# An adaLN block on eight cores: the second chunk's norm rows sent through GpSimd's DMA queue, and the last scaled tile split ahead of the norm

## The diff under test

Chunk 1's row store and the load that spreads it are issued by GpSimd, with two semaphores of their own, ahead of the loads of modulation steps 39 to 42; ScalarE no longer issues or awaits them. On ScalarE `hi(1, 3)` comes right behind `md_evict(33)`, and `prep_hi(2, 6)` (the last prepared weight tile) behind `md_evict(34)`. On VectorE `lo(1, 3)`, `prep_lo(2, 6)` and `traw(1, 3)` now come ahead of `apply(1, 0)` and `apply(1, 1)`. The loads of token tiles stay where they are.

```diff
...
 
         s_c3 = sem("s_c3")
         s_c4 = sem("s_c4")
+        s_e3 = sem("s_e3")
+        s_e4 = sem("s_e4")
         s_vr = sem("s_vr")
         s_sd = sem("s_sd")
         s_rs = sem("s_rs")
...
                 gp.dma_start(out=mr_of(l), in_=mr_d[l % 2].partition_broadcast(128)
                              ).then_inc(s_b4, 16)
 
+            def spread_second():
+
+                gp.wait_ge(s_rs, 2)
+                gp.dma_start(out=mr_d[1].rearrange("j (p i) -> p j i", i=4),
+                             in_=NT[:]).then_inc(s_e3, 16)
+                gp.wait_ge(s_e3, 16)
+                gp.dma_start(out=mr_of(1), in_=mr_d[1].partition_broadcast(128)
+                             ).then_inc(s_e4, 16)
+
             def add_x(n, i):
                 k = SEQ[n][1]
                 if i == 2:
...
                 mod_load(u)
             for n, (t, k) in enumerate(SEQ):
                 if n == 1:
+                    spread_second()
                     for u in range(39, 43):
                         mod_load(u)
                 if n == 2:
...
                 b = q % 2
                 if i == 0:
                     if l < 2:
-                        ve.wait_ge(s_c4, 16 * (l + 1))
+                        ve.wait_ge((s_c4, s_e4)[l], 16)
                     else:
                         ve.wait_ge(s_b4, 16 * (l - 1))
                 if of_x(l):
...
                     scan(n - 1, 3)
                 if t == 3 and pt == 1:
                     scan(n - 1, 1)
+                lo(n, 3)
                 if n == 1:
                     prep_lo(2, 6)
+                traw(n, 3)
+                if n == 1:
                     apply(lp, 0)
                     apply(lp, 1)
-
-                lo(n, 3)
-                traw(n, 3)
                 if t == 3 and pt == 1:
                     scan(n - 1, 3)
                 if n == 0:
...
                 if L == 4 * K and K:
                     sc.wait_ge(s_rs, 2 * K - 2 if K > 1 else 1)
                     if K < 3:
-                        sc.wait_ge(s_c3, 16 * K)
+                        sc.wait_ge((s_c3, s_e3)[K - 1], 16)
                     else:
                         sc.wait_ge(s_b3, 16 * (2 * K - 4))
                 sc.wait_ge(s_xt[XT_SEM[L]], 16 * XT_SEM[:L + 1].count(XT_SEM[L]))
...
                 if n == 1:
                     tokens(1, 1, 1, 1)
                     sqrt(1)
-                    spread_store(1)
-                    prep_hi(2, 6)
                 if n == 2:
                     md_evict(40)
                 if pt == 2:
...
                     copies(n, CP2, 2, 4)
                 elif n == 1:
                     md_evict(33)
-                    spread_load(1)
-                    for u in range(34, 37):
+                    hi(n, 3)
+                    md_evict(34)
+                    prep_hi(2, 6)
+                    for u in range(35, 37):
                         md_evict(u)
                     copies(n, CP2, 0, 1)
                     md_evict(37)
                     copies(n, CP2, 1, 2)
                     md_evict(38)
                     copies(n, CP2, 2, 4)
-                    hi(n, 3)
                 elif n == 2:
                     copies(n, CP2, 0, 1)
                     md_evict(42)
```

## The program it belongs to

```python
mod = (_silu(c) @ wmod).reshape(16, 6, 1, -1)
sa, ca, ga, sb, cb, gb = (mod[:, i] for i in range(6))
ga, gb = (2 * (g >= 0) - 1) * jnp.maximum(jnp.abs(g), 0.25)      # each of the two
h = _layernorm(x) * (1 + ca) + sa                                # x is (16, 4096, 1024) f32
h = h @ w_in.T + b_in
h = scan over tokens: state = sigmoid(a) * state + b * h
x = x + ga * (h @ w_out.T + b_out)
h = _layernorm(x) * (1 + cb) + sb
x = x + gb * jnp.tanh(((h @ weight) @ aux_weight1) @ aux_weight2 + bias)
```

## Baseline

| | before |
|---|---|
| median time | 1998.64 us |
| time of the profiled execution | 2000.91 us |
| its span on the slowest core, and the range of all cores | 1998.6 us (1990.9 to 1998.6) |
| TensorE matmuls busy | 1962.9 us (98%) |
| VectorE, ScalarE, GpSimd busy | 1523.0, 1219.2, 91.5 us |
| chunk 1's row store on ScalarE's queue: issued, to landing | at 296.62 us, 13.9 us |
| chunk 1's load of the rows on ScalarE's queue: issued, to landing | at 310.58 us, 10.9 us |
| chunk 0's row store on ScalarE's queue: issued, to landing | at 121.1 us, 22.6 us |
| granted TensorE clock, 311.7 to 317.8 us | 0.57 |
| granted TensorE clock, 333.4 to 337.9 us | 0.56 |
| granted TensorE clock, 317.8 to 328.3 us and 337.9 to 345.7 us | 1.00 |
| one block of a product at full clock (starts at 337.97 and 340.56 us) | 2.59 us |

### Its profile

How to read it: one execution, slowest core, us unless ns; L and a number is a source line. 1 busy time by engine, 2 the same in 40 slices (tenths; PEclk the granted TensorE clock), 3 DMA queues, 4 the chain that set the end, 5 groups by cost and what they waited for, 6 DMA issues and landing times.

```text
span 1998.6 us, 27829 instructions; the slowest of 8 cores (1990.9 to 1998.6 us)
## 1 busy us (share of the span) xinstructions
PE 1962.9 (98%) x9952; PEld 904.7 (45%) x9952; DVE 1523.0 (76%) x1139; ACT 1219.2 (61%) x1481; POOL 91.5 (5%) x136
## 2 busy tenths in 40 slices
PE   7999997999999999999999999999999999999998
PEld 3455543444444444444444444444444444444443
DVE  4628896778588976888588958897688958888873
ACT  5645764546865576547755676558755775435484
POOL 0001000000000000000000000000000000000000
PEclk9999998999999999999999999999999999999999
DMA  9999997855697658865786569774886569636577
GB/s 303 335 292 292 278 319 195 263 195 187 168 229 233 217 165 211 247 216 174 184 232 224 196 173 216 225 253 149 199 244 214 198 168 222 209 106 187 195 170 165
DMA packets 65429, 432.00 MB, mean 216 GB/s; under 512 B 8720, under 2 KB 8944, under 8 KB 16400
## 3 DMA queue, kind: packets, MB, share of 16 engines
q1 hardware_dynamic: 46512, 330.47, 51.5%
q0 software_dynamic: 17440, 97.64, 21.5%
q10 hardware_dynamic: 1344, 2.11, 0.4%
HBM read 340.94 MB, written 89.26 MB: 215 GB/s over the span
## 4 chain that ended last, share of the span: by engine, by line
PE 95%; DMA 2%; DVE 1%; ACT 1%; issue 1%; ACTq 0%; DVEq 0%; SPq 0%; POOLq 0%
PE z L607 17%; PE z L609 17%; PE z L612 17%; PE w L607 14%; PE w L609 13%; PE w L612 13%; PE w L629 1%; DMA mr_d<-NT 1%; DMA XR<-wmod 1%; DVE YB L864 0%; PE z L650 0%; PE w L679 0%; PE z L652 0%; PE z L629 0%; PE z L654 0%
## 5 line engine op out<-in xcount | busy, mean ns | idle before, releaser
L607 PE MATMUL z<-OR,WR 128*128 128x512 bf16 x1632 | 619.8, 380 | 6.9 <-ACT SV L1268 5.3
L609 PE MATMUL z<-OR,WR 128*128 128x512 bf16 x1632 | 619.5, 380 | 0.0
L607 PE MATMUL w<-OR,WR 128*128 128x512 bf16 x1280 | 486.4, 380 | 1.1 <-ACT MRW L1222 1.1
L609 PE MATMUL w<-OR,WR 128*128 128x512 bf16 x1280 | 486.1, 380 | 0.0
L612 PE MATMUL z<-OR,WR 128*128 128x512 bf16 x1632 | 419.1, 379 | 0.0
L612 PE MATMUL w<-OR,WR 128*128 128x512 bf16 x1280 | 328.6, 379 | 0.0
L607 PEld LDWEIGHTS z<-OR,WR 128*128 128x128 bf16 x1632 | 159.8, 98 | 203.8 <-issue 15.5
L612 PEld LDWEIGHTS z<-OR,WR 128*128 128x128 bf16 x1632 | 159.8, 98 | 193.1 <-issue 0.8
L609 PEld LDWEIGHTS z<-OR,WR 128*128 128x128 bf16 x1632 | 159.9, 98 | 189.0 <-issue 0.8
L607 PEld LDWEIGHTS w<-OR,WR 128*128 128x128 bf16 x1280 | 125.5, 98 | 154.7 <-issue 7.3
L612 PEld LDWEIGHTS w<-OR,WR 128*128 128x128 bf16 x1280 | 125.4, 98 | 151.4 <-issue 0.8
(11 more groups left out here) (186 smaller groups left out, 2078.5 us busy)
## 6 DMA issues: line engine op xcount, KB each, us to landing
WR<-ws_d SPq DMA_DIRECT2D x168, 1024.0 KB, 7.2
XA<-x SPq DMA_DIRECT2D x32, 1024.0 KB, 14.2
SQ<-xt SPq DMA_DIRECT2D x28, 1024.0 KB, 7.4
out<-XC SPq DMA_DIRECT2D x28, 1024.0 KB, 10.9
out<-XC POOLq DMA_DIRECT2D x28, 1024.0 KB, 13.9
XC<-x POOLq DMA_DIRECT2D x21, 1024.0 KB, 11.5
SS<-mr_d POOLq DMA_DIRECT2D x14, 1024.0 KB, 5.6
XR<-wmod POOLq DMA_DIRECT2D x24, 512.0 KB, 11.4
```

Of the source, the lines that this page charges most:

```text
L607: te.matmul(ps[:], WR[:, wslot, 0, kk, c], OR[:, oslot, 0, kk, :], start=(first and kk == 0), stop=False, skip_group_check=True)
L609: te.matmul(ps[:], WR[:, wslot, 0, kk, c], OR[:, oslot, 1, kk, :], start=False, stop=False, skip_group_check=True)
```

## Measured

Change in run time: -0.49%.

The changed kernel takes 0.9951 of the time before, with a 95% interval of 0.9927 to 0.9975: 9.8 us less. Its profiled execution took 1988.59 us beside 2000.91 us before. Its slowest core is core 6 with a span of 1986.6 us; before, it was core 0 with 1998.6 us. Some executions of every kernel here are much slower, with the cores of one die at a lower granted clock (two of four of the changed kernel: 2296.02 and 2345.61 us, at 0.83 to 0.86), and the ratios leave them out.

The account below looks back on a forecast made before the run. TensorE was taken to bound the kernel; one product won, four blocks of 2.59 us, 10.4 us off 1998.8 us, with the remaining waits and low clock unchanged, gave 1988.5 us, range 1983 to 1994.5.

Parts of the forecast that it names:

- the spread would get no shorter: Chunk 1's row store and load through GpSimd's queue: 13.36 and 9.7 us, against 13.9 and 10.9 us before.
- the start of the later product goes by the rows: Product 4's `lo` stands behind `apply`, done near 333.1 us; TensorE begins product 4 at 333.4 us instead of product 3.
- both waits would go: TensorE's waits of 8.38 us for a modulation eviction and 5.12 us at product 3's start are both taken off.
- only one product's worth be won: Product 4 instead of product 3 begins at 333.4 us, winning four blocks of 2.59 us, 10.4 us; other waits stay.
- what stands around product 4: TensorE waits about 6 us at product 4, with the low clock behind that wait as before.
- VectorE has less to do behind the norm, so nothing later should eat this: On VectorE, one `lo` and one `traw` less behind the norm, so nothing later should eat the 10.4 us won.

## Afterwards

### Why the prediction was right

**The main cause.** In one multiplication near 300 us, made of products 0 to 6, TensorE's product 3 was kept back by the rows of mean and rstd that are stored to DRAM and spread to all partitions, and the change lets one more product run before they are needed. Before, VectorE's half of product 3's operand split (`lo`) stood behind two `apply` of the norm, which waited for the rows until 321.60 us, and product 3 started at 333.44 us. After, that half is done near 305.6 us. The rows come at 321.87 us, as late as before, but now it is product 4 that starts at 333.72 us. A product is 10.4 us; 9.8 us were measured, with an interval of about 5 us to either side. With VectorE's order alone put back the kernel took 0.9999 of the time before, with product 3 again 11.86 us behind the rows.

**That the spread would get no shorter held on average, and not quite on the slowest core.** From the store's issue to `apply` it took 22.4 us before and 22.7 us after, as means of the eight cores. But the range was 20.1 to 25.7 us before and 22.0 to 23.1 us after, and on the slowest core it went from 25.0 to 23.0 us: 13.9 and 10.9 us for store and load through ScalarE's queue, 9.1 and 13.1 us through GpSimd's. The gain is not mainly a faster queue: with the rows on GpSimd's queue and only VectorE's order put back it was gone.

**That the start of the later product goes by the rows held.** The distance from the rows' arrival to the product behind them was 11.84 us before, 11.85 after, 11.86 with VectorE's order put back, 11.85 with the store made twice, where the rows came at 341.11 us and the time was 0.9997 of before. With no spread at all the time was 0.9908 of before, so the rows' transfers still cost the changed kernel about 8.6 us.

**That both waits would go (8.38 us for the modulation eviction, 5.12 us at product 3), and only one product's worth be won, held, and it needed both engines' parts.** With the transfers back on ScalarE's queue and VectorE's new order kept, the kernel took 0.999 of the time before (interval 0.998 to 1.0001). ScalarE stood 19.0 us behind the store on the slowest core and TensorE 15.6 us behind ScalarE. The rows landed near 328.1 us there, and by the distance of 11.85 us they would have let a product start near 340.0 us; product 3 came to its turn at 341.43 us, so the new order had nothing to win. On cores with a store of 9 to 10 us it won 6 to 7 us. With ScalarE's half of product 3's operand split, `hi(1, 3)`, alone put back behind the copies the kernel took 0.9968, since VectorE could not make its half until 326.03 us and the norm had to start behind that split, `prep_lo` and `traw`; of the gain this part is the smaller one, about 3.4 us.

**The step that missed: what stands around product 4.** The forecast was a wait of TensorE of about 6 us there, low clock behind it, and nothing lost later. Measured on the slowest core were 1.81 us, full clock (granted 1.00 from 334 to 345 us), and 1.54 us at product 5 for VectorE's eviction, which starts at 344.67 us behind the last `apply`. The 4 us missing from the first wait had been spent ahead of it: this core reached the stretch 1.8 us later, and product 2 waited 2.51 us for its weight tile, which I had not looked for. From product 0 to product 5 the slowest core needed 12.3 us less than before. That is 10.4 us for the product, 1.9 us for the low clock that product 3 had run into before (12.3 us long) and product 4 did not, and 1.5 us for rows that came earlier, counted from the start of product 0, less 1.5 us for the new wait at product 5. The forecast had only the first of these four. That the others came to no more than 1.9 us is in part luck, and the ratio, with its 5 us to either side, could not have told them.

The sum survived because the start of product 4 is a maximum, of TensorE's own arrival and the rows plus 11.85 us; what delays the first and not the second costs nothing. The low clock behind product 4's start hardly counted either. On core 0 the wait at product 4 was 3.71 us and the clock fell to 0.68 (333.4 to 337.8 us), on core 2 it was 3.32 us and the clock stayed at 1.00, and yet product 5 started 23.9 and 23.7 us behind the rows: core 2 waited 1.32 us for VectorE's eviction and core 0 did not.

**"VectorE has less to do behind the norm, so nothing later should eat this" was wrong in its second half.** VectorE gets to the eviction for product 5 4.1 us earlier than before (344.67 against 348.80 us), but TensorE wants the bank 12.0 us earlier: at 344.1 us, 10.4 us behind the start of product 4, instead of 356.10 us. Before, the first part of that eviction was over 6.6 us ahead of product 5, and that slack no longer suffices; the rest is the wait of 1.5 us. On core 0, where product 4 ran at the low clock, the same eviction cost nothing.

### What to carry to other kernels

When a late input holds one engine, look for the operand work of the next product that stands behind it in another engine's order without needing it: pulling it ahead wins up to that product's whole length, even though the input comes no earlier. Check that each engine in the chain is free for it, since here VectorE's new order without the freed ScalarE gave 0.999, and the freed ScalarE without the new order 0.9999. Look at every core: the gain is that of the slowest, and here it hung on how long one small store took there. And sum a stretch as the maximum of two chains, not as a list of waits: a wait ahead of the point where they meet is worth nothing until the other chain is shortened.

### What the runs showed of the hardware

An 8 KB store in pieces of 16 bytes was slow and uneven. Through ScalarE's queue, the store and the step to the load's issue took 7.5 to 17.8 us on the eight cores before, and up to 19.4 us with the transfers put back. Through GpSimd's queue it took 7.6 to 11.4 us in the two runs of the changed kernel, up to 15.0 us for the second store where it was made twice, and 12.4 to 16.8 us for the same store of later chunks where the load waited for it. The row stores of the other norm, as large but in pieces of 512 bytes, took 2.3 to 6.0 us to the next issue, from 403 us to the end of both kernels; the one at 638.66 us took 2.40 us. The Trainium skill ("DMA: Bandwidth & Descriptors", "Anatomy of one DMA") puts a transfer's fixed cost at about 2 us, mostly the wait for the write's receipt. The shortest of these stores agree with that total; no run here shows how it divides. The Trainium skill also says, under "Queues, rings and completion order", that each DMA engine takes turns between the queues it has work for, packet by packet. No run here shows the turns; the DMA engines were busy for 0.96 of the time from 303 to 318 us before. Whether the load of the engines or the store's many short pieces cost the 7 to 19 us stays open: the stores in longer pieces fell where the engines were busy for 0.02 to 0.62 of the time, the later ones in short pieces where it was 0.67 to 0.93, and the short pieces may be part of that load.

A shorter store did not bring the rows forward by as much. On the slowest cores of four runs store and load took 13.9 + 10.9, 9.1 + 13.1, 10.8 + 15.7 and 19.3 + 5.8 us. Over the eight cores before, the step from the store's issue to the load's ranged over 10.3 us and the whole spread up to `apply` over 5.6 us. It is no rule: in the changed kernel timed again the step ranged over 3.8 us and the whole over 6.7 us (20.6 to 27.3). A load that is issued sooner among the other transfers would explain the first, but no run varied that alone.
